# Second graph-attention layer: one score fill per tile, scores of opposite sign, and the output copied and turned later

**Profile.** The page is one execution under the profiler, slowest core; times in us unless marked ns, Lnnn a source line. Parts: engine busy times, 40 slices in busy tenths (PEclk is TensorE's granted clock), DMA queues, the critical chain, the costliest instruction groups (busy, mean ns, idle before and its releaser), DMA issues. The chain is left out here.

```text
span 4919.4 us, 142630 instructions
## 1 busy us (share of the span) xinstructions
PE 4783.8 (97%) x47106; PEld 2753.0 (56%) x47106; DVE 4591.2 (93%) x5912; ACT 3707.9 (75%) x5774; POOL 1246.8 (25%) x5134
## 2 busy tenths in 40 slices
PE   6999999999999999999888999999999999999999
PEld 3444444444444444444445666666666666666666
DVE  8999999999999999999789999999999999999997
ACT  4665566666666666666427999999999999999998
POOL 2555555555555555555300000000000000000000
PEclk8999999999999999999998999999999999999999
DMA  8555552323423233232422111321113212232120
GB/s 320 180 166 168 182 136 64 80 69 72 112 65 84 64 92 92 68 81 64 138 81 113 59 61 73 134 77 58 68 66 135 77 58 75 80 114 77 58 76 25
DMA packets 257483, 474.89 MB, mean 97 GB/s; under 512 B 52064, under 2 KB 150880, under 8 KB 232848
## 3 DMA queue, kind: packets, MB, share of 16 engines
q1 hardware_dynamic: 257424, 474.17, 31.3%
HBM read 406.52 MB, written 67.57 MB: 96 GB/s over the span
## 5 line engine op out<-in xcount | busy, mean ns | idle before, releaser
L778 ACT ACTIVATE b_z<-b_z,b_nm 128x1024 f32<-128x1024 f32 x1024 | 1168.7, 1142 | 689.6 <-POOLq L575 688.6
L729 DVE CUSTOM_DVE_ANT_0 b_z<-b_s_ps,mask 128x1024 f32<-128x1024 f32 x1024 | 1205.9, 1213 | 149.3 <-PE b_s_ps L598 147.5
L1136 ACT ACTIVATE d_z<-d_z,d_nm 128x1024 f32<-128x1024 f32 x1024 | 1186.8, 1159 | 21.8 <-DVE d_nm L1084 21.8
L1156 ACT ACTIVATE d_pt<-d_t_ps 128x1024 f32<-128x1024 f32 x1024 | 1053.8, 1029 | 41.7 <-PE d_t_ps L988 41.7
L598 PE MATMUL b_s_ps<-b_k,b_q 64*32 64x512 f32 x16384 | 1022.0, 598 | 26.9 <-DVE b_mx L729 15.6
L988 PE MATMUL d_t_ps<-ident,d_z 128*128 128x128 f32 x8192 | 1016.3, 277 | 0.4 <-ACT d_pt L1156 0.4
L1004 PE MATMUL d_o_ps<-d_pt,v 128*64 128x256 f32 x8192 | 997.5, 385 | 0.0
L988 PEld LDWEIGHTS d_t_ps<-ident,d_z 128*128 128x128 f32 x8192 | 885.2, 141 | 167.9 <-ACT d_z L1136 77.9
L741 DVE STREAM_TRANSPOSE b_z<-b_z 128x1536 f32<-128x1536 f32 x512 | 908.1, 1774 | 4.7 <-ACT b_z L778 4.7
L1056 DVE SCALAR_TENSOR_TENSOR d_z<-d_f_low,f,d_f_bc 128x2048 f32<-128x2048 f32 (+1 forms) x256 | 737.0, 2879 | 1.3 <-DMA d_f_low<-f 1.3
L1074 DVE CUSTOM_DVE_ANT_0 d_z<-d_z,mask 128x2048 f32<-128x2048 f32 (+1 forms) x256 | 721.4, 2818 | 0.2 <-DVE d_z L1056 0.2
(11 more groups left out here) (89 smaller groups left out, 3197.0 us busy)
## 6 DMA issues: line engine op xcount, KB each, us to landing
mask<-masks SPq DMA_DIRECT2D x128, 1024.0 KB, 6.7
mask<-masks SPq DMA_DIRECT2D x384, 256.0 KB, 6.5
b_adj<-in_adj SPq DMA_DIRECT2D x32, 2048.0 KB, 7.9
masks<-mask SPq DMA_DIRECT2D x128, 256.0 KB, 4.0
b_q<-queries SPq DMA_DIRECT2D x256, 64.0 KB, 2.4
d_f_bc<-f SPq DMA_DIRECT2D x8, 2048.0 KB, 7.2
d_f_low<-f SPq DMA_DIRECT2D x8, 1536.0 KB, 10.9
b_k<-in_keys SPq DMA_DIRECT2D x8, 1024.0 KB, 5.3
```

Source lines behind the costliest of these rows:

```text
L729: nc.vector.tensor_tensor_reduce(out=z[:, sl, g, :], in0=s_ps[:, bank:bank + 2, :].rearrange("p b n -> p (b n)"), in1=mask[:, slot, g, :], ...
L778: nc.scalar.activation(z[:, sl, g, :], z[:, sl, g, :], ACT.Exp, bias=nm[:, sl, g:g + 1], accum_out=rs[:, sl, g:g + 1]).then_inc(s["exp"], 1)
L1136: nc.scalar.activation(zc, zc, ACT.Exp, bias=nm[:, v8:v8 + 1], accum_out=rs[:, v8, e:e + 1]).then_inc(s["exp"], 1)
L1156: nc.scalar.activation(pt[:, b % PT - 1:b % PT + 1, :], t_ps[:, b % 4 - 1:b % 4 + 1, :], ACT.Copy).then_inc(s["evac"], 1)
```

**Starting point.**

| What | Value |
|---|---|
| Median of three runs | 4922.29 us |
| Profiled execution, its own time | 4921.2 us |
| Its span | 4919.4 us |
| Busy in the span: TensorE, VectorE, ScalarE | 97%, 93%, 75% |
| Busy in 3100 to 3600 us: TensorE, VectorE, ScalarE | 500.00, 483.45, 467.76 us |
| Granted TensorE clock in the same 500 us | 1.00 |
| First pass of scores (line 1053), 2048 and 1024 columns, mean | 1282 and 750 ns |
| Pass that adds PSUM (line 1074), 1024 columns, mean | 1217 ns |
| Maximum of a tile (line 1084), mean | 152 to 155 ns |
| ScalarE's wait before the copy of the sums (line 1146), at 3604.62 us | 0.95 us |

**Reference program.**

```python
h = jnp.maximum(_layernorm(x, axis=-1), 0.0)
h = jnp.einsum('nf,kfp->knp', h, W)                       # 8 heads of 64
f1 = jnp.einsum('knp,kp->kn', h, a[:, :64, 0])
f2 = jnp.einsum('knp,kp->kn', h, a[:, 64:, 0])
e = jax.nn.leaky_relu(f2[:, :, None] + f1[:, None, :], negative_slope=0.2)
e = jnp.where(adj[None, :, :] > 0, e, -1e16)
att = jax.nn.softmax(e, axis=-1)
x = x + jnp.transpose(jnp.einsum('knm,kmp->knp', att, h), (1, 0, 2)).reshape(4096, 512)
```

**Patch.** In both layers the mask constant changes its sign, and the masked pass subtracts where it added; in the second layer the scores themselves are made with the opposite sign, the row's minimum takes the place of the maximum, and the exponential scales by -1. The minimum over the first part of a tile is passed into the pass over its second part as the start value, so the separate maximum over the parts goes. Every tile now takes one PSUM fill, for its first 1024 columns; the three-operand pass and the SBUF-masked pass cover the other 3072. VectorE does the next tile's first pass ahead of the even tile's last masked pass. ScalarE's copy of the sums moves from step 3 to step 5, and TensorE's turn of them from the second to the third group of steps.

```diff
-NEG = -float(2 ** 53)
+FAR = float(2 ** 53)
 LOWEST = -3.0e38
+HIGHEST = 3.0e38
...
-            nc.vector.tensor_copy(f_rows[:, 0], tf[:]).then_inc(s["f_rows"], 1)
-            nc.vector.tensor_scalar(f_rows[:, 1], tf[:], ALPHA, None, ALU.mult).then_inc(s["f_rows"], 1)
+            nc.vector.tensor_scalar(f_rows[:, 0], tf[:], -1.0, None, ALU.mult).then_inc(s["f_rows"], 1)
+            nc.vector.tensor_scalar(f_rows[:, 1], tf[:], -ALPHA, None, ALU.mult).then_inc(s["f_rows"], 1)
...
-            nc.vector.tensor_scalar(f2[:], f2[:], ALPHA - 1.0, None, ALU.mult).then_inc(s["f2"], 1)
+            nc.vector.tensor_scalar(f2[:], f2[:], 1.0 - ALPHA, None, ALU.mult).then_inc(s["f2"], 1)
...
                 nc.vector.tensor_tensor_reduce(
                     out=z[:, sl, g, :], in0=s_ps[:, bank:bank + 2, :].rearrange("p b n -> p (b n)"),
-                    in1=mask[:, slot, g, :], scale=1.0, scalar=LOWEST, op0=ALU.add, op1=ALU.max,
+                    in1=mask[:, slot, g, :], scale=1.0, scalar=LOWEST, op0=ALU.subtract, op1=ALU.max,
                     accum_out=mx[:, sl, g:g + 1]).then_inc(s["masked"], 1)
@@ -814,7 +815,7 @@
 
 
     EK, EW = 4, N // 4
-    M_UNIT = 5
+    M_UNIT = 4
     LAG = 2
     PT = 8
     UP = 2 * GROUPS
@@ -824,14 +825,13 @@
         pt = sb("pt", [P, PT, 512], F32)
         o_sb = sb("o_sb", [P, 2, 2 * P], F32)
         res = sb("res", [P, 2, SUB, P], F32)
-        mx = sb("mx", [P, 8, 3], F32)
-        nm = sb("nm", [P, 8], F32)
+        mx = sb("mx", [P, 8, 2], F32)
         rs = sb("rs", [P, 8, EK], F32)
         rsum = sb("rsum", [P, 2, 2], F32)
         rinv = sb("rinv", [P, 2, 2], F32)
         f_bc = sb("f_bc", [P, 2, N], F32)
         f_low = sb("f_low", [P, 2, N - QTR], F32)
-        parts = sb("parts", [35, 2, HALF], BF16)
+        parts = sb("parts", [35, 2, QTR], BF16)
         ident16 = sb("ident16", [P, P], BF16)
         ones16 = sb("ones16", [35, P], BF16)
         t_ps = ctx.enter_context(nc.psum_tensor("d_t_ps", [P, 4, 512], F32))
@@ -839,7 +839,7 @@
         s_ps = ctx.enter_context(nc.psum_tensor("d_s_ps", [P, 2, 512], F32))
 
         s = {n: sem("d_" + n) for n in (
-            "masked", "max", "exp", "leaky", "turned", "evac", "pv", "o_copied", "o_turned", "added", "sums", "filled",
+            "masked", "exp", "leaky", "turned", "evac", "pv", "o_copied", "o_turned", "added", "sums", "filled",
             "made16", "passed_dve")}
         key_in = [sem(f"d_key_in{i}") for i in range(2)]
         low_in = [sem(f"d_low_in{i}") for i in range(2)]
@@ -880,10 +880,10 @@
                 if p:
                     last = 4 * GROUPS * p - (3 if h2 == 0 else 1)
                     sp.wait_ge(s["leaky"], 2 * (last + 1))
-                    sp.wait_ge(s["filled"], 3 * (last + 1))
+                    sp.wait_ge(s["filled"], 2 * (last + 1))
                 k = 2 * p + h2
                 for row in (0, 32):
-                    sp.dma_start(parts[row:row + 3, h2, :], part_dram[:, k, :HALF]).then_inc(part_in[h2], 16)
+                    sp.dma_start(parts[row:row + 3, h2, :], part_dram[:, k, :QTR]).then_inc(part_in[h2], 16)
                 sp.dma_start(f_bc[:, h2, :], f_dram[0, k:k + 1, :].to_broadcast([P, N])).then_inc(key_in[h2], 16)
                 sp.dma_start(f_low[:, h2, :], f_dram[1, k:k + 1, QTR:].to_broadcast([P, N - QTR]))\
                     .then_inc(low_in[h2], 16)
@@ -947,32 +947,24 @@
             w = 2 * u.j + c
             eng.wait_ge(mask_in[2 * (w % 8 // 4) + w % 2], u.loop * 4 + 16 * (w // 8 + 1))
 
-        def masked_count(u, c, k):
-
-            return u.at(M_UNIT, 5 * (c // 2) + 3 * (c % 2) + k)
-
         @block.tensor
         def _(pe):
-            def fill(u, c, k):
+            def fill(u, c):
 
 
                 if not u.has_tile(c):
                     return
                 w = (2 * u.j + c) % 8
                 h2, mslot = (w // 2) % 2, 2 * (w // 4) + w % 2
-                if k == 0:
-                    pe.wait_ge(part_in[h2], (u.at(1, c // 2) // UP) * 32 + 32)
-                    mask_wait(pe, u, c)
-                if k or u.fixed is None or 2 * u.fixed + c > 0:
-                    pe.wait_ge(s["masked"], masked_count(u, c, 0) + 1 if k else
-                               masked_count(u, c - 1, 1 if c % 2 else 0) + 1)
+                pe.wait_ge(part_in[h2], (u.at(1, c // 2) // UP) * 32 + 32)
+                mask_wait(pe, u, c)
+                if u.fixed is None or 2 * u.fixed + c > 0:
+                    pe.wait_ge(s["masked"], u.at(M_UNIT, 2 * c - 1))
                 for i in range(2):
-                    cols = slice((2 * k + i) * 512, (2 * k + i + 1) * 512)
-                    pe.matmul(s_ps[:, i, :], ident16[:], mask[:, mslot, cols], start=True, stop=False)
+                    pe.matmul(s_ps[:, i, :], ident16[:], mask[:, mslot, i * 512:(i + 1) * 512], start=True, stop=False)
                 for i in range(2):
-                    cols = slice((2 * k + i) * 512, (2 * k + i + 1) * 512)
                     row = 32 * i
-                    pe.matmul(s_ps[:, i, :], ones16[row:row + 3, :], parts[row:row + 3, h2, cols],
+                    pe.matmul(s_ps[:, i, :], ones16[row:row + 3, :], parts[row:row + 3, h2, i * 512:(i + 1) * 512],
                               start=False, stop=True).then_inc(s["filled"], 1)
 
             def turn(u, b):
@@ -1020,15 +1012,13 @@
 
             def body(u):
                 for b0 in range(0, BLK, 4):
-                    if b0 == 0:
-                        fill(u, 2, 1)
                     if b0 == 4:
-                        fill(u, 3, 0)
+                        fill(u, 3)
                     for b in range(b0, b0 + 4):
                         turn(u, b)
                     if b0 == 8:
-                        fill(u, 4, 0)
-                    if b0 == 4:
+                        fill(u, 4)
+                    if b0 == 8:
                         turn_out(u)
                     for b in range(b0 - LAG, b0 - LAG + 4):
                         weigh(u, b)
@@ -1044,45 +1034,35 @@
                     return
                 v8 = (2 * u.j + c) % 8
                 h2 = (v8 // 2) % 2
-                first = QTR if c % 2 else HALF
                 dve.wait_ge(low_in[h2] if k else key_in[h2], (u.at(1, c // 2) // UP) * 16 + 16)
                 if u.fixed is None or 2 * u.fixed + c >= 4:
-                    dve.wait_ge(s["turned"], u.at(BLK, BLK * ((c - 4) // 2) + (BLK if k else BLK * first // N)))
+                    dve.wait_ge(s["turned"], u.at(BLK, BLK * ((c - 4) // 2) + (BLK if k else BLK // 4)))
                 dve.sem_inc(s["passed_dve"], 1)
                 if k == 0:
-                    nc.vector.tensor_scalar(z[:, v8 % 4, :first], f_bc[:, h2, :first], 1.0 - ALPHA, f2_of(u, c),
-                                            ALU.mult, ALU.max).then_inc(s["leaky"], 1)
+                    nc.vector.tensor_scalar(z[:, v8 % 4, :QTR], f_bc[:, h2, :QTR], 1.0 - ALPHA, f2_of(u, c),
+                                            ALU.mult, ALU.min).then_inc(s["leaky"], 1)
                 else:
-                    nc.vector.scalar_tensor_tensor(out=z[:, v8 % 4, first:], in0=f_low[:, h2, first - QTR:],
-                                                   scalar=f2_of(u, c), in1=f_bc[:, h2, first:], op0=ALU.add,
-                                                   op1=ALU.max).then_inc(s["leaky"], 1)
+                    nc.vector.scalar_tensor_tensor(out=z[:, v8 % 4, QTR:], in0=f_low[:, h2, :],
+                                                   scalar=f2_of(u, c), in1=f_bc[:, h2, QTR:], op0=ALU.add,
+                                                   op1=ALU.min).then_inc(s["leaky"], 1)
 
             def masked_part(u, c, k):
                 if not u.has_tile(c):
                     return
                 v8 = (2 * u.j + c) % 8
                 mslot = 2 * (v8 // 4) + v8 % 2
-                quarters = 1 if c % 2 else 2
-                dve.wait_ge(s["leaky"], u.at(4, 2 * c + (2 if k == quarters else 1)))
-                if k == quarters:
+                dve.wait_ge(s["leaky"], u.at(4, 2 * c + k + 1))
+                if k:
                     mask_wait(dve, u, c)
-                    cols, add = slice(k * QTR, N), mask[:, mslot, k * QTR:]
+                    dve.wait_ge(s["masked"], u.at(M_UNIT, 2 * c + 1))
+                    cols, add, least = slice(QTR, N), mask[:, mslot, QTR:], mx[:, v8, 0:1]
                 else:
-                    dve.wait_ge(s["filled"], u.at(6, 6 * (c // 2) + 4 * (c % 2) + 2 * k + 2))
-                    cols, add = slice(k * QTR, (k + 1) * QTR), s_ps[:].rearrange("p b n -> p (b n)")
+                    dve.wait_ge(s["filled"], u.at(4, 2 * c + 2))
+                    cols, add, least = slice(0, QTR), s_ps[:].rearrange("p b n -> p (b n)"), HIGHEST
                 dve.sem_inc(s["passed_dve"], 1)
                 nc.vector.tensor_tensor_reduce(
```

(28 more changed lines are left out.)

**Effect.** Faster: a run takes 0.77% less time than it did.

The changed kernel takes 4883.74 us, the median of four runs (4883.28 to 4884.33), where the kernel before took 4922.33 us in the same comparison. The ratio is 0.9923, with a 95% interval of 0.9905 to 0.9940.

A forecast was written before the change was run, and what follows sets the result against it. TensorE bounds the second layer at 18.0 us a unit; without one fill VectorE becomes the bound at about 17.7. About 0.3 us less over 128 units gives 38 us: 4922 - 38 = 4884 us, range 4856 to 4912.

The forecast's parts named there:

- VectorE 0.5 us behind it: Second layer, before the change: VectorE idles nearly only in one wait of 0.44 to 0.48 us per unit for TensorE's fill.
- 17.7 us: VectorE's unit in the second layer after the change: 17.5 us plus a sum of +0.2 us, making it the bound.
- -0.3 us for the two small instructions: VectorE, second layer: the two separate maxima go, saving 0.3 us a unit with their gaps.
- the other terms: VectorE per unit: 17.5 us before; -1.1 for one fill-fed pass gone; -0.3 for two maxima with their gaps.
- about 17.2 us: TensorE's unit in the second layer, down from 18.0 us, with one fill of three gone.
- the later turn free: Second layer: the later turn of the output still comes before VectorE reads it; no cost was counted.
- 4845 us: Faster case: fewer small instructions save VectorE more than their spacing shows, so its unit stays near 17.4 us.
- The loop of waits through the four score buffers: VectorE's three-operand pass waits for turns, they for exponentials, these for VectorE: +0.7 us, 18.4 a unit, 4970 us; slower 0.08.

**Why the prediction was right.**

**What bounded the kernel.** The prediction said that TensorE set the end in the second layer, at 18.0 us for a unit of two tiles, with VectorE 0.5 us behind it and waiting once a unit for a fill of the score banks. That held. With the third fill kept and everything else of the change that could help VectorE, the kernel took 4922.9 us, the time before, and TensorE was busy in 500.00 of 500 us.

**The main cause.** One of three fills per unit is gone (0.85 us of TensorE), and VectorE, which took over its work, became the bound at 17.73 us a unit against 18.03 before; the 0.293 us by which the mean unit fell give 37.5 of the 38.6 us in 128 units. It is shown from both sides: with 0.44 us more TensorE work in each unit the time stayed (4881.9 us, a ratio of 0.9922 to the kernel before against 0.9923), and with about 1 us less VectorE work it fell to 4827.9 us, where VectorE waited for TensorE again. The prediction had 17.7 us and 38 us, and 4884 us against the measured 4883.74.

**What the two parts are worth.** With the fill taken away alone, and the small reductions over a tile's parts kept, the kernel took 4906.4 us, a ratio of 0.9971: 14 us. Folding the reduction into the second pass gives the other 24 us, and only then, because it relieves VectorE: with three fills it gave nothing. The prediction's -0.3 us for the two small instructions, less the 0.06 us that a start value read from SBUF costs in each of two passes (3414 against 3350 ns), is 0.18 us, and times 128 that is 23 us. The prediction had left the 0.06 us per pass out; its VectorE unit came to 17.7 us all the same, and the measured one is 17.73. So the closeness of the total is partly luck: the term left out is 0.12 us a unit, 15 us in all of a forecast gain of 38, and the other terms, rounded to a tenth (17.5, 1.1 and 0.3 us), by chance made up for it.

**The later copy and turn.** The prediction gave them no part, and with both at their old places the changed kernel took 4882.2 us. But it also took TensorE to fall to about 17.2 us, with the later turn free, and there it missed: TensorE needs 17.29 us, the unit that was left when VectorE was relieved. The turn of the output takes 0.59 us of TensorE behind a fill and 0.48 us behind the 128-column turns. That is hidden while VectorE sets the end. With three fills, where TensorE does, the late place made the kernel 17 us slower than before (4937.2 us), and the old place gave them back (4922.9 us); the 0.11 us explains 14 of the 17.

**The ways to another time.** The prediction allowed 4845 us if VectorE's small instructions overlapped further. They did not: the spacing of starts in the timeline, not the sum or the saving of mean durations, gave VectorE's real need. The loop of waits through the four score buffers, told as the strongest way to a slower kernel, did not close. In the changed kernel VectorE waits for no other engine in the unit; instead ScalarE waits for VectorE's minimum (73.2 us in 107 units) and TensorE for ScalarE's copy (23.3 us). VectorE's wait for the turns showed only in the kernel with less VectorE work (58.5 us in 110 units), where TensorE sets the pace.

**Reading TensorE's share.** The Trainium skill, page Perfetto Trace Analysis, section Identifying the Most-Contended Engine, says that occupancy is a fair measure for VectorE and ScalarE, while matmul busy time is a poor one for how close TensorE is to its limit, as its instructions are pipelined. The trace of the changed kernel agrees: TensorE showed 493.90 of 500 us busy, that is 0.2 us idle in a unit, where 0.44 us more work a unit fitted in with no change in time. In the kernel with less VectorE work, which TensorE bounded, it showed 494.04 us, because two matmul records a unit are missing there (3997 matmuls beside 4052 weight loads). VectorE's share did tell the two apart, 497.97 against 482.19 us.

**What to carry to other kernels.**

When two engines stand within 3% of each other, moving work from the first to the second pays at most the gap, so price what the second takes on, and then take away from the second: here the move gave 14 us and the small reductions folded away gave 24 more. Take an engine's need per step from the spacing of starts, and test for slack by adding work to one engine and leaving out some of another's. A change of place that costs nothing on an engine with slack may cost once that engine is the bound again.

**What was not expected of the hardware.**

- The same four f32 matmuls of 64 columns, which turn the output, took 0.59 us to the next matmul right behind a bf16 fill whose last matmuls have 3 rows, and 0.48 us behind f32 turns. Which part of the switch costs this was not tried apart.
- A start value read from SBUF makes the masked pass with reduction 0.06 us longer than a constant does, 3414 against 3350 ns at 3072 columns.
- TensorE took 0.44 us more work in a unit of 17.73 us with no change in time, though its trace showed only some 0.2 us of idle time in a unit. From start to start the slack shows in full: 16 turns with the wait among them took 2.23 us to the fill behind them, where they took 1.80 us in the kernel before. The modelled ends of matmuls hide the rest.
